# Two PSUM banks for the up products, three accumulators for the down products, and a last evacuation in three parts

### What is the reference?

```python
def _L0_attn_ref(x, ...):
    ...
    x = x + attn_out
    h = _layer_norm(x, ln2_g, ln2_b)
    h = jax.nn.gelu(h @ W1 + b1, approximate=False) @ W2 + b2
    return x + h

def _L0_ffn_ref(x, w_gate, w_up, w_down):
    ...
    gate = jax.nn.silu(_bitlinear(x, w_gate))
    up = _bitlinear(x, w_up)
    return _bitlinear(gate * up, w_down)

x = _layernorm(x + _L0_attn_ref(x, ...), axis=-1)
x = _layernorm(x + _L0_ffn_ref(x, w_gate, w_up, w_down), axis=-1)
```

### What was edited?

The up products get two PSUM banks in place of four, so `c_up` number n waits for the GELU of n - 2 in place of n - 4. The down products get three accumulators in place of two, so a tile waits for the evacuation of the tile three before it. The waits of the first tiles, and the PSUM addresses of stage D, are set to match. The transposes of stage D's first tile move from the middle of tile 15's down product (step 16 of 32) to step 24. The evacuation of tile 15 is no longer one block at the end of stage C: its three parts follow VectorE's first three products of stage D.

```diff
-    p_h = [ps(f"p_h{i}", [128, 512], F32, stC) for i in range(4)]
-    p_mlp = [ps(f"p_mlp{i}", [128, 1024], F32, stC) for i in range(2)]
+    p_h = [ps(f"p_h{i}", [128, 512], F32, stC) for i in range(2)]
+    p_mlp = [ps(f"p_mlp{i}", [128, 1024], F32, stC) for i in range(3)]
...
-    p_g = [ps(f"p_g{i}", [128, 512], F32, stD) for i in range(2)]
+    p_g = [ps("p_g0", [128, 512], F32, stD)]
+    p_d = ps("p_d", [128, 1024], F32, stD)
+    p_g.append(ps("p_g1", [128, 512], F32, stD))
     p_u = [ps(f"p_u{i}", [128, 512], F32, stD) for i in range(2)]
     p_trd = [p_tr0, ps("p_trd1", [128, 1024], BF16, stD)]
-    p_d = ps("p_d", [128, 1024], F32, stD)
...
-            if n >= 4:
-                pe.wait_ge(c_gel, n - 3)
+            if n >= 2:
+                pe.wait_ge(c_gel, n - 1)
...
-            elif ic < 4:
-                pe.wait_ge(b_exp, len(b_groups))
...
                 if t == 0:
+                    pe.wait_ge(b_exp, len(b_groups))
+                elif t == 1:
                     pe.wait_ge(b_nrm, 64)
                     pe.wait_ge(b_ev, 32)
                     pe.wait_ge(wm_done, 1)
-                elif t == 1:
+                elif t == 2:
                     pe.wait_ge(tb_rel, len(tb_uses))
                 else:
-                    pe.wait_ge(c_q, t - 1)
+                    pe.wait_ge(c_q, t - 2)
...
-                    if t == 15 and ic == 16:
+                    if t == 15 and ic == 24:
                         d_trx(0)
...
         def c_evac(t):
-            x, ty = s_x01[t % 2], s_tiny
+            c_evac_sum(t)
+            c_evac_max(t)
+            c_evac_quant(t)
+
+        def c_evac_sum(t):
+            x = s_x01[t % 2]
             v.wait_ge(c_w2, t + 1)
...
+
+        def c_evac_max(t):
+            x, ty = s_x01[t % 2], s_tiny
             v.wait_ge(c_rs, t + 1)
...
+
+        def c_evac_quant(t):
+            x, ty = s_x01[t % 2], s_tiny
+            qf = p_mlp[t % 3]
...
-            elif kind == "evac":
+            elif kind == "evac" and i < 15:
                 c_evac(i)
...
                 d_h_of(t, oc)
+                if t == 0 and oc < 3:
+                    (c_evac_sum, c_evac_max, c_evac_quant)[oc](15)
```

More of the change, by code:

```diff
@@ L643, in c_up @@
                 pe.wait_ge(w1_ld[ic // 4], 16)
-            if n >= 4:
-                pe.wait_ge(c_gel, n - 3)
+            if n >= 2:
+                pe.wait_ge(c_gel, n - 1)
             for k in range(8):
                 w0 = (ic // 4) * 4096 + k * 512 + (ic % 4) * 128
-                mm = pe.matmul(p_h[n % 4][:], s_w1b[:, w0:w0 + 128],
+                mm = pe.matmul(p_h[n % 2][:], s_w1b[:, w0:w0 + 128],
                                s_xn2t[:].rearrange("p (q k n) -> p q k n", q=4, k=8)[:, :, k, :],
@@ L701, in pe_prog @@
                     pe.wait_ge(wm_done, 1)
-                elif t == 1:
+                elif t == 2:
                     pe.wait_ge(tb_rel, len(tb_uses))
                 else:
-                    pe.wait_ge(c_q, t - 1)
+                    pe.wait_ge(c_q, t - 2)
                 for h2 in range(2):
-                    pe.matmul(p_mlp[t % 2][:, h2 * 512:(h2 + 1) * 512], s_one3[:],
+                    pe.matmul(p_mlp[t % 3][:, h2 * 512:(h2 + 1) * 512], s_one3[:],
                               s_b2r[:, h2 * 512:(h2 + 1) * 512], start=True, stop=False,
@@ L717, in pe_prog @@
                     for h2 in range(2):
-                        mm = pe.matmul(p_mlp[t % 2][:, h2 * 512:(h2 + 1) * 512],
+                        mm = pe.matmul(p_mlp[t % 3][:, h2 * 512:(h2 + 1) * 512],
                                        s_h1t[:, ic * 512 + qs * 128:ic * 512 + (qs + 1) * 128],
@@ L1029, in c_evac @@
         def c_evac(t):
-            x, ty = s_x01[t % 2], s_tiny
+            c_evac_sum(t)
[3 more added lines that the diff above has]
+            x = s_x01[t % 2]
             v.wait_ge(c_w2, t + 1)
             v.wait_ge(c01_ld[t % 2], 16 * (t // 2 + 1))
-            chained(v.tensor_add(x[:], x[:], p_mlp[t % 2][:]))
+            chained(v.tensor_add(x[:], x[:], p_mlp[t % 3][:]))
             dv.inc(v.bn_stats(s_bn[:, 0:6], x[:, 0:512]))
@@ L1049, in c_evac @@
             chained(v.tensor_scalar(ty[:, 3:4], ty[:, 2:3], 127.0, None, ALU.mult))
-            qf = p_mlp[t % 2]
+        def c_evac_quant(t):
+            x, ty = s_x01[t % 2], s_tiny
+            qf = p_mlp[t % 3]
             chained(v.tensor_scalar(qf[:], x[:], ty[:, 3:4], MAGIC, ALU.mult, ALU.add))
@@ L1240, in act_prog @@
                 a.wait_ge(c_w1, n + 1)
-                a.activation(s_h1t[:, ic * 512:(ic + 1) * 512], p_h[n % 4][:], AF.Gelu,
+                a.activation(s_h1t[:, ic * 512:(ic + 1) * 512], p_h[n % 2][:], AF.Gelu,
                              bias=s_b1c[:, ic:ic + 1]).then_inc(c_gel, 1)
```

### Where does the old version spend its time?

The page is one execution under the profiler, slowest core; times in us unless marked ns, Lnnn a source line. Parts: engine busy times, 40 slices in busy tenths (PEclk is TensorE's granted clock), DMA queues, the critical chain, the costliest instruction groups (busy, mean ns, idle before and its releaser), DMA issues.

```text
span 1790.3 us, 29956 instructions; the slowest of 8 cores (1776.5 to 1790.3 us)
## 1 busy us (share of the span) xinstructions
PE 1654.2 (92%) x10156; PEld 782.5 (44%) x10156; DVE 1048.1 (59%) x1702; ACT 694.4 (39%) x916; POOL 227.2 (13%) x339
## 2 busy tenths in 40 slices
PE   4699978888888999989999998999999999999997
PEld 2344433344444444434444443444444444444443
DVE  5557755666545668778888755344444444444443
ACT  3356646799989232511302202222222222222221
POOL 2000023422212111111222210000000000000000
PEclk9799989999999999999999999999999999999999
DMA  9658786564467588885765674000000000110000
GB/s 192 172 160 252 221 196 166 166 178 168 146 160 191 176 235 302 277 260 177 229 236 197 202 272 147 1 30 30 30 30 30 30 30 31 37 39 31 24 26 35
DMA packets 82166, 246.73 MB, mean 138 GB/s; under 512 B 10713, under 2 KB 27225, under 8 KB 79074
## 3 DMA queue, kind: packets, MB, share of 16 engines
q1 hardware_dynamic: 61874, 163.01, 28.8%
q0 software_dynamic: 14384, 58.73, 12.9%
q10 hardware_dynamic: 5760, 23.07, 3.9%
HBM read 216.44 MB, written 53.50 MB: 151 GB/s over the span
## 4 chain that ended last, share of the span: by engine, by line
PE 59%; DVE 16%; DMA 11%; issue 7%; ACT 4%; SPq 1%; DVEq 1%; POOL 1%; ACTq 0%; POOLq 0%
PE p_d L754 12%; PE p_g L741 12%; PE p_u L741 12%; PE p_h L648 4%; ACT b_pt L1209 4%; PE p_mlp L718 4%; PE p_ac L555 3%; PE p_st L528 3%; DMA c_wst<-wgt 2%; PE p_trd L434 2%; PE p_hj L460 2%; DMA c_wst<-wut 2%; DVE c_wst L1022 2%; DVE c_wst L1023 2%; PE p_hj L478 2%
## 5 line engine op out<-in xcount | busy, mean ns | idle before, releaser
L1209 ACT ACTIVATE b_pt<-p_st,a_bneg 128x1024 bf16<-128x1024 f32 (+1 forms) x288 | 286.6, 1073 | 50.2 <-PE p_st L528 47.7
L1085 DVE SCALAR_TENSOR_TENSOR d_h<-p_u,g_dcu,d_sg 128x512 f32<-128x512 f32 x128 | 95.8, 749 | 326.4 <-PE p_u L741 325.8
L741 PE MATMUL p_g<-d_wg,d_xqt 128*128 128x512 fp8e4 x1024 | 243.5, 381 | 5.7 <-DVE d_h L1085 4.4
L741 PE MATMUL p_u<-d_wu,d_xqt 128*128 128x512 fp8e4 x1024 | 241.9, 379 | 0.0
L754 PE MATMUL p_d<-d_wd,d_hqt 128*128 128x512 fp8e4 x1024 | 231.1, 379 | 0.9 <-ACT d_hqt L1267 0.9
L718 PE MATMUL p_mlp<-c_w2b,c_h1t 128*128 128x512 bf16 x1024 | 229.4, 385 | 0.0
L648 PE MATMUL p_h<-c_xn2t,c_w1b 128*128 128x512 bf16 x1024 | 223.9, 379 | 0.2
L1295 ACT ACTIVATE d_sg<-p_g,g_dcg 128x512 f32<-128x512 f32 x128 | 88.0, 687 | 315.0 <-PE p_g L741 315.0
L1241 ACT ACTIVATE c_h1t<-p_h,c_cols 128x512 bf16<-128x512 f32 x128 | 87.9, 687 | 279.3 <-PE p_h L648 275.2
L718 PEld LDWEIGHTS p_mlp<-c_w2b,c_h1t 128*128 128x128 bf16 x1024 | 101.7, 99 | 125.4 <-issue 8.5
L741 PEld LDWEIGHTS p_u<-d_wu,d_xqt 128*128 128x128 bf16 x1024 | 100.3, 98 | 121.1 <-issue 0.5
(11 more groups left out here) (146 smaller groups left out, 1727.5 us busy)
## 6 DMA issues: line engine op xcount, KB each, us to landing
a_wst<-wgt SPq DMA_DIRECT2D x32, 512.0 KB, 5.2
a_wst<-wut SPq DMA_DIRECT2D x32, 512.0 KB, 5.8
c_wst<-wgt SPq DMA_DIRECT2D x32, 512.0 KB, 6.6
c_wst<-wut SPq DMA_DIRECT2D x32, 512.0 KB, 5.2
c_wst<-wdt SPq DMA_DIRECT2D x32, 512.0 KB, 5.1
scr_w<-c_wq POOLq DMA_DIRECT2D x96, 128.0 KB, 4.9
c_wmc<-wdt ACTq DMA_DIRECT2D x20, 512.0 KB, 7.2
b_xt<-x SPq DMA_DIRECT2D x16, 512.0 KB, 4.9
```

Source lines behind the costliest of these rows:

```text
L741: mm = pe.matmul(p[n % 2][:], s_xqt[t % 2][:, k * 128:(k + 1) * 128], w8[:, k * INNER + oc * 512:k * INNER + (oc + 1) * 512], start=(k == ...
L1085: v.scalar_tensor_tensor(h[:, oc * 512:(oc + 1) * 512], p_u[n % 2][:], s_dcu[:, t:t + 1], s_sg[n % 2][:], ALU.mult, ALU.mult).then_inc(d_h, 1)
L1209: a.activation(s_pt[n % 4][:].rearrange("p (s q) -> p s q", s=2)[:, :, lo:512], p_st[n % 2][:].rearrange("p (s q) -> p s q", s=2)[:, :, lo ...
```

### How long did it take before?

| what | value |
| --- | --- |
| time, median of 3 runs | 1791.81 us (1791.8 to 1794.34) |
| the profiled execution: its time, and the span of its slowest core (core 4) | 1791.8 us, 1790.3 us |
| spans of the 8 cores | 1776.5 to 1790.3 us |
| TensorE, VectorE, ScalarE, GpSimd busy | 92%, 59%, 39%, 13% |
| stage C, from the first down product to the last | 657.3 to 1072.1 us |
| matmuls of one down tile, undisturbed | 13.98 us |
| eight matmuls of a gate or up product in stage D, undisturbed | 1.73 us |
| one round's 32 up products | 55.4 us |

### What did the forecast say?

The prediction took TensorE to bound stages C and D, so its idle time there is what can be won. The terms 0.3 + 5.7 + 3.3 + 3 - 1 gave about 11 us, hence 1780.5 us, range 1775 to 1787.

### Did it help?

About level: a run takes 0.39% less time than it did.

The changed kernel is faster: 0.9961 of the kernel before, 95% interval 0.9945 to 0.9977, that is 7.0 us of 1791.8 (4.1 to 9.9). Its median over ten runs is 1788.24 us, beside 1794.91 us for the kernel before in the same comparison; the medians contain runs in which the cores of one die had a lower clock, while the ratio, and every single time given further on, does not. The profiled execution of the changed kernel took 1782.57 us, with spans of 1769.9 to 1781.0 us on its cores (core 5 is the slowest).

A forecast was written before the change was run, and what follows sets the result against it.

The forecast's parts named there:

- round 1's wait for an accumulator: Stage C, round 1: of TensorE's 7.5 us wait at most 0.3 us are won, as round 2 needs the down weights' total.
- round 2's wait and its low clock: Stage C, round 2: the 3.2 us accumulator wait goes, and 2.5 us of lower clock behind it: 5.7 us won.
- the first transposes of stage D find their input: End of stage C: transposes eight steps later no longer wait for input: 2.3 us, and about 1 for the clock.
- start of stage D, the evacuation in three parts: Start of stage D: of 6.2 us lost to VectorE's whole evacuation, about 3 us are won by splitting it.
- up weights late at stage D: Stage D, starting earlier: weights landing late may take back 1 us.
- round 0, with two up banks: Up products of stage C: two banks cost nearly nothing, a GELU taking 0.69 us against 1.73 us of the product beside it.

### Why was the prediction right in direction and too large in size?

The kernel became faster, by 7.0 us (4.1 to 9.9) where about 11 were forecast; 1788.24 us lies just above the range of 1775 to 1787. Part of that excess is the base: the forecast counted from 1791.81 us, and the kernel before took 1794.91 us in the same comparison; 7.0 us below 1791.8 would be 1784.8, inside the range. The gain itself is at the low end of what the range allowed, some 5 to 17 us. Term by term, measured as means over the eight cores of the profiles before and after:

| term | forecast, us won | measured |
| --- | --- | --- |
| round 1's wait for an accumulator | 0.3 | 1.0 (within scatter) |
| round 2's wait and its low clock | 5.7 | 5.2 |
| the first transposes of stage D find their input | 3.3 | -1.7 |
| start of stage D, the evacuation in three parts | 3.0 | 4.8 |
| up weights late at stage D | -1.0 | 0, no wait for them in the profile |
| round 0, with two up banks | 0 | -0.8 |
| sum | 11.3 | 8.6 (by unrounded means) |

**What made the kernel faster.** Two things, of nearly equal weight, and each was shown by itself. The third accumulator took the wait out of round 2: 114.4 us in place of 119.5, and 114.5 with the banks changed and the evacuation left whole. The evacuation in three parts took 4.8 us out of the start of stage D: 31.3 us in place of 36.0, and 31.0 with the split put into the kernel before by itself. In the kernel's time the banks alone gave a ratio of 0.9979 (0.9964 to 0.9994), the split alone 0.9964, with an interval (0.9926 to 1.0003) that just reaches 1; so the time by itself does not divide the 7.0 us between the two, and the stretches do.

**The step that failed** is "The transposes, eight steps later, find their input": TensorE transposes stage D's first tile inside the last down product, and the change does it eight of its 32 steps later. Forecast were 3.3 us won there; the stretch from round 3's first up product to stage D's first gate product got 1.7 us longer, and five of eight cores still waited 2.1 to 3.5 us. The prediction moved TensorE's need 3.4 us later (eight steps of 0.43 us) but also had TensorE arrive 5 us earlier, and took for granted that the input would come forward as well. It hardly does. These rows give the issue of the gate weights and of the input's loads on the slowest core, first before (stage C's first up product at 583.78 us), then after (583.30):

```profile
1025.92 5.31 ACTq L1258 DMA_DIRECT2D d_wg<-scr_w  x8
...
1055.21 0.88 SPq L1475 DMA_DIRECT2D d_xq<-scr_xq  x2
```

```profile
1025.56 4.46 ACTq L1272 DMA_DIRECT2D d_wg<-scr_w  x8
...
1049.85 1.11 SPq L1489 DMA_DIRECT2D d_xq<-scr_xq  x2
```

Counted from stage C's first up product, the weights left at 442.1 us before and 442.3 after, because in the program they wait until VectorE's last ternary tile is stored; the input's load left 4.9 us earlier, and so closer behind them (24.3 us after their first issue, not 29.3), took 11.1 us in place of 7.9, and landed only 1.7 us earlier. On the mean of the eight cores it left 5.1 us earlier and landed 1.2 us earlier. With that load issued ahead of the weights, no core waited, and the stretch from stage C's first up product to tile 1 of stage D shrank from 513.8 to 511.7 us, against 522.4 before: 10.7 us won, nearly the forecast sum. With the load left in its place and the up weights sent later, it landed in 3.7 to 5.5 us, where it had taken 8.9 to 12.6, and no core waited either. So the late input comes from the DMA engines, which it shares with the weights, and without it the sum would have come out to within 1 us, though by terms that were off both ways. A part of the -1.7 us is scatter: the kernel with the banks alone, the same program up to that point, took 114.5 us for the stretch, not 115.8.

The same term was also too large to start with. The 2.3 us were read on the slowest core; on the eight cores the stretch to stage D was 114.1 us before, against 112.7 us without any wait, so that at most 1.4 us were to be had on the mean.

**A term that came out by luck** is round 2's, 5.2 us against 5.7. The forecast read that wait on the slowest core, 3.25 us, the shortest of the eight; their mean was 4.9 us. Beside the 112.2 us that round 2 takes without any wait, the 119.5 us before contain 7.3 us of wait and low clock, and the forecast put this too low. On the other side it gave the wait that moves out of round 1 no low clock: TensorE now idles right ahead of round 2, whose up products then took 57.55 us, not 55.41, on the slowest core, and round 2 114.4 us. That costs 2.1 us that stood in no term. With the total of the down weights computed earlier, and so without that wait, round 2 took 112.2 us on six of eight cores.

**What was right.** Round 1's 7.5 us were not won. The third accumulator let TensorE run ahead, and it then waited 5.9 to 9.1 us for the total of the down weights, which VectorE computes in an unchanged queue. The 1.0 us in the table is no gain to build on: four kernels with the same program in round 1 gave 120.6, 121.2, 121.4 and 122.0 us there, and the kernel before 121.6. With the total moved one evacuation forward, rounds 1 and 2 took 9.7 us less and the stretch to stage D grew by 10.2 us, to the same 513.8 us in all: the wait moved to the input of stage D. With that total earlier and the input's load ahead of the weights, both in one kernel, it came down to 508.7 us, and the up weights and the evacuation of tile 14 held TensorE next.

**Sizes that were off.** The start of stage D gave 4.8 us and not 3: the wait left over was 0.9 to 1.8 us, not 2, and the clock did not drop behind it (the product after a wait of 1.76 us took 1.89 us, where after 4.36 us one took 3.52). The forecast also compared unlike numbers there: 3.52 us is a row's length, and the row of an undisturbed product has 1.89 us; 1.73 us is the distance from one product to the next. Round 0 took 0.8 us more with two up banks, the other rounds nothing more. Of the 0.8 us, 0.4 are seen on half of the cores, where the third product waited for the first GELU behind a table load of 1.28 us; the rest is within the scatter of that round between cores (73.5 to 75.4 us before, 74.0 to 75.5 after).

**What the time adds.** Of the 8.6 us, 7.0 show in the means of the cores' spans (1783.6 to 1776.6 us), because the cores came to stage C 1.6 us later in the profile of after, in a part of the program ahead of the change; why stays open. Over all runs the ratio gives 7.0 too, with an interval that holds 8.6.

### What carries over to other kernels?

Before a wait is counted as won, look for what the engine meets next and ask whether that moves with it: here the third accumulator's gain met a total computed in VectorE's fixed queue, and then a load that shared the DMA engines with 8 MB of weights whose start VectorE set. A transfer that is needed early belongs ahead of a long burst in issue order, not behind it; its latency in the burst (8.9 to 12.6 us) says nothing of its latency without it (3.7 to 5.5 us). A wait that moves takes its low clock along, and where it lands that clock may no longer be hidden (2.1 us here). And read a wait on all cores before it goes into a sum: the slowest core of one profile may be the only one, or one of a few, that has it.

### What did the hardware show beyond that?

The price of an idle stretch of TensorE is not its length alone: behind waits of 3.25 and 7.1 us the next work took 2.5 and 2.1 us longer, with the granted clock at 0.50 right behind the second, while behind a wait of 1.76 us nothing was added. The length of the wait does not settle it: of two waits for the same load in the kernel before, one of 2.33 us was followed by a granted clock of 0.70 and the stretch to stage D took 4.0 us more than without a wait, while one of 2.29 us on another core left the clock at 1.00 and cost 2.4 us. Cutting one wait of 4.4 us down to 1.3 us on the mean so won 4.8 us. And a load issued 4.9 us earlier landed only 1.7 us earlier, because it was issued into a burst of weights that kept its place.
